# A two-layer graph attention with experts: where head 0 of each layer starts, and how the second layer's first shift rows reach all partitions

**Trace summary.** How to read it: one execution, slowest core, us unless ns; L and a number is a source line. 1 busy time by engine, 2 the same in 40 slices (tenths; PEclk the granted TensorE clock), 3 DMA queues, 4 the chain that set the end, 5 groups by cost and what they waited for, 6 DMA issues and landing times. The chain is left out here.

```text
span 1511.3 us, 24068 instructions
## 1 busy us (share of the span) xinstructions
PE 1265.2 (84%) x7020; PEld 1118.7 (74%) x7021; DVE 901.6 (60%) x1706; ACT 509.4 (34%) x1008; POOL 591.1 (39%) x483
## 2 busy tenths in 40 slices
PE   5877777879998597879999993887899999999960
PEld 3433335569998386669999993887899999999960
DVE  5888888968885795547775551333343444444445
ACT  5777871157772285321211110111111111111110
POOL 4000000000000000660017756889887763547885
PEclk9999999989999889979999996999999999999985
DMA  5577200201100100882349957666766653545558
GB/s 197 202 293 293 111 2 21 70 1 36 36 0 1 69 3 16 263 291 95 124 159 397 341 190 245 211 218 214 226 221 211 205 187 117 181 157 173 175 196 280
DMA packets 100775, 242.87 MB, mean 161 GB/s; under 512 B 11681, under 2 KB 45355, under 8 KB 99948
## 3 DMA queue, kind: packets, MB, share of 16 engines
q1 hardware_dynamic: 67532, 137.53, 27.3%
q10 hardware_dynamic: 26784, 73.15, 13.8%
q0 software_dynamic: 6400, 31.46, 6.0%
HBM read 156.32 MB, written 85.78 MB: 160 GB/s over the span
## 5 line engine op out<-in xcount | busy, mean ns | idle before, releaser
L1447 POOL TENSOR_TENSOR w_lo<-raw,w_hi 128x768 fp32r<-128x768 f32 x162 | 301.1, 1859 | 176.4 <-PE banks L1605 94.8
L1605 PE MATMUL banks<-w_hi,x_hi 128*128 (+1 forms) x828 | 294.7, 356 | 51.6 <-POOL w_lo L1447 51.6
L1744 ACT CAST x_hi<-banks 128x384 fp32r<-128x384 f32 x140 | 67.3, 481 | 644.1 <-issue 193.0
L1605 PE MATMUL banks<-w_hi,x_lo 128*128 (+1 forms) x828 | 283.1, 342 | 0.0
L1605 PE MATMUL banks<-w_lo,x_hi 128*128 (+1 forms) x828 | 282.5, 341 | 0.0
L851 PE MATMUL banks_a<-h,weights 128*128 128x194 f32 (+1 forms) x1200 | 185.2, 316 | 27.1 <-DVE weights L995 26.5
L851 PEld LDWEIGHTS banks_a<-h,weights 128*128 128x128 f32 x1200 | 182.7, 195 | 33.3 <-DVE weights L995 28.6
L1605 PEld LDWEIGHTS banks<-w_hi,x_hi 128*128 128x128 f32 x828 | 160.4, 194 | 53.2 <-issue 53.2
L1605 PEld LDWEIGHTS banks<-w_lo,x_hi 128*128 128x128 f32 x828 | 160.2, 193 | 0.0
L1605 PEld LDWEIGHTS banks<-w_hi,x_lo 128*128 128x128 f32 x828 | 159.3, 192 | 0.0
L1431 POOL TENSOR_SCALAR w_hi<-raw 128x768 fp32r<-128x768 f32 x162 | 144.7, 893 | 8.1 <-DMA raw<-in_sWu 8.1
(11 more groups left out here) (243 smaller groups left out, 2119.0 us busy)
## 6 DMA issues: line engine op xcount, KB each, us to landing
list_dram<-h SPq DMA_DIRECT2D x5, 4608.0 KB, 13.8
x_row<-list_dram ACTq DMA_DIRECT2D x52, 384.0 KB, 3.7
raw<-in_gWg SPq DMA_DIRECT2D x96, 192.0 KB, 2.6
raw<-in_gWu SPq DMA_DIRECT2D x96, 192.0 KB, 3.1
raw<-in_gWd SPq DMA_DIRECT2D x48, 384.0 KB, 3.3
y_dram<-y ACTq DMA_DIRECT2D x48, 384.0 KB, 2.9
y_dram<-h SPq DMA_DIRECT2D x5, 1536.0 KB, 17.2
shift_rows<-shift_dram SPq DMA_DIRECT2D x6, 1280.0 KB, 5.8
```

Source lines behind the costliest of these rows:

```text
L1447: nc.gpsimd.tensor_tensor(w_lo[:, b, q * D:(q + 1) * D], r, hi.bitcast(F32), ALU.subtract).then_inc(piece_cut, 1)
L1605: last = nc.tensor.matmul(ps[:, 0:I], rows[b][:, k, :], piece(buffer, w, k, which * I, I), start=(k == 0 and m == 0), stop=(k == KD - 1 an ...
L1744: nc.scalar.copy(x_hi[b][:, 3 * part:3 * part + 3, :], ps_x[:, 0:I]).then_inc(x_hi_ready, 1)
```

**Old kernel.**

| | before |
|---|---|
| time, median of 3 (lowest, highest) | 1507.14 us (1506.5, 1512.32) |
| profiled execution: time, span | 1513.0 us, 1511.3 us |
| PE busy | 1265.2 us, 84% of the span |
| DVE busy | 901.6 us, 60% |
| ACT busy | 509.4 us, 34% |
| L986 DVE `upper`, mean of one | 1518 ns |
| head 0 of layer one: first products | 323.58 us from the start |
| head 0 of layer two: first products | 531.81 us from the start |

**Task.**

```python
def gat_conv(x, src, dst, W, a_src, a_dst, bias, H, C, n):   # layer 1: H=4, C=192; layer 2: H=2, C=96
    h = (x @ W).reshape(n, H, C)
    s_src = (h * a_src).sum(-1)
    s_dst = (h * a_dst).sum(-1)
    e = jax.nn.leaky_relu(s_src[src] + s_dst[dst], NEG_SLOPE)
    emax = jax.ops.segment_max(e, dst, num_segments=n)
    ee = jnp.exp(e - emax[dst])
    denom = jax.ops.segment_sum(ee, dst, num_segments=n)
    alpha = ee / denom[dst]
    out = jax.ops.segment_sum(alpha[:, :, None] * h[src], dst, num_segments=n)
    return out.reshape(n, H * C) + bias
...
out1 = gat_conv(x_norm, src, dst, W1, a_src1, a_dst1, b1, H1, C1, N)
out2 = gat_conv(out1, src, dst, W2, a_src2, a_dst2, b2, H2, C2, N)
combined = jnp.concatenate([x, out2], axis=-1)
return combined @ Wu + bu          # behind it: a residual, a norm and 16 experts with 4 chosen per row
```

**Modification.** In layer one the first two steps of head 0 (low branch, larger branch, exponential) stand ahead of the second pair's shifts on ScalarE and VectorE, and their weighing stands between the reductions of heads 2 and 3. Head 3's maxima use the PSUM banks of head 2, and on TensorE the turn of the second pair's shifts stands behind step 1 of head 0. In layer two 20 products of a shift column, broadcast, with the identity put head 0's two shift rows into PSUM in all partitions; ScalarE copies one row and VectorE the other to SBUF. The DMA's broadcast remains for head 1; the turn of the shifts for it stands behind the second half of tile 7 on TensorE, and ScalarE's copy of it ahead of head 0's first low part. The diff, cut to its core:

```diff
-        one = Layer(1, H1, C1, (5, 5, 5, 0), (7, 7))
-        two = Layer(2, H2, C2, (1, 4), (7,))
+        one = Layer(1, H1, C1, (5, 5, 5, 5), (7, 7))
+        two = Layer(2, H2, C2, (1, 4), (3,))
-                            if h < 2 and L is two:
-                                sp.wait_ge(one.bound_ready, (h + H1 - 1) * T)
-                            if h % 2 == 1:
+                            if L is two and h == 0:
+                                continue
+                            if L is two:
+                                sp.wait_ge(one.bound_ready, H1 * T)
+                            elif h % 2 == 1:
                                 sp.wait_ge(L.rows_in[0], (h // 2 + 1) * 16)
...
@@ -736,7 +741,9 @@
                 def low_part(L, h, s):
 
                     n = h * T + s
-                    if s == 0:
+                    if s == 0 and L is two and h == 0:
+                        act.wait_ge(low_row_out, 1)
+                    elif s == 0:
                         act.wait_ge(L.rows_in[h % 2], (h // 2 + 1) * 16)
-                def attend(L, extra):
+                def raise_e(L, n):
+                    act.wait_ge(L.bound_ready, n + 1)
+                    w = weights[n % T % RING]
+                    nc.scalar.activation(w[:, 0:NODES], w[:, 0:NODES], ACT.Exp).then_inc(L.exp_ready, 1)
+
+                def attend(L, extra, raised=0):
                     total = L.heads * T
-                    for n in range(2):
-                        low_part(L, 0, n)
                     for n in range(total):
                         h, s = n // T, n % T
                         if s == 2 and h >= 1:
@@ -770,9 +780,8 @@
                                 work(t)
                         if n + 2 < total:
                             low_part(L, (n + 2) // T, (n + 2) % T)
-                        act.wait_ge(L.bound_ready, n + 1)
-                        w = weights[s % RING]
-                        nc.scalar.activation(w[:, 0:NODES], w[:, 0:NODES], ACT.Exp).then_inc(L.exp_ready, 1)
+                        if n >= raised:
+                            raise_e(L, n)
                     divide(L, L.heads - 1)
 
                 act.wait_ge(shift_found, 1)
@@ -781,8 +790,12 @@
                     take_x0(t)
                     if t == 4:
                         shifts_home(one, 0)
+                for n in range(2):
+                    low_part(one, 0, n)
+                for n in range(2):
+                    raise_e(one, n)
                 shifts_home(one, 1)
-                attend(one, {})
+                attend(one, {}, raised=2)
                 for t in range(T):
                     b = t % 2
                     act.wait_ge(turned, t + 1)
@@ -795,7 +808,12 @@
                 act.wait_ge(projected, T)
                 normalise(EARLY_TILES)
                 take_x0(EARLY_TILES)
+                act.wait_ge(rows_made, 1)
+                nc.scalar.copy(shift_rows[0][:, 1, 0:NODES], banks[:, 3:6, :].rearrange("p b c -> p (b c)")[:, 0:NODES])\
+                    .then_inc(low_row_out, 1)
                 shifts_home(two, 0)
+                for n in range(2):
+                    low_part(two, 0, n)
                 attend(two, {0: [(normalise, EARLY_TILES + 1)], 5: [(take_x0, EARLY_TILES + 1)],
                              9: [(normalise, EARLY_TILES + 2)], 14: [(take_x0, EARLY_TILES + 2)]})
...
+
+                def spread_first():
+
+
+                    pe.wait_ge(two.shifts_ready, 1)
+                    for which, first in ((1, 3), (0, 6)):
+                        for t in range(T):
+                            bank = (first + t // 4 - 1) % 7 + 1
+                            last = nc.tensor.matmul(banks[:, bank, (t % 4) * P:(t % 4 + 1) * P],
+                                                    two.shifts[:, 0, which, t:t + 1].to_broadcast([P, P]), ident[:, :],
+                                                    start=True, stop=True, skip_group_check=True)
+                        last.then_inc(rows_made, 1)
 
                 def attend(L, extra):
                     for h in range(L.heads):
@@ -853,6 +883,8 @@
                                                         start=(s == 0 and j % L.per_bank == 0), stop=(s == T - 1),
                                                         skip_group_check=True)
                             last.then_inc(L.weights_used, 1)
+                            if L is one and n == 1:
+                                turn_shifts(one, 1)
                             for tile, parts in extra.get(n, ()):
                                 if parts is None:
                                     turn_x0(tile)
@@ -907,7 +939,6 @@
                 pe.wait_ge(x0_out, EARLY_TILES)
                 pe.wait_ge(u_added, 2 * EARLY_TILES)
                 turn_best(one, 3)
-                turn_shifts(one, 1)
                 attend(one, {})
                 for t in range(T + 1):
                     if t < T:
@@ -920,9 +951,11 @@
                 upper(t, range(0, KD))
                 for h in range(H2):
                     turn_best(two, h)
-                turn_shifts(two, 0)
+                spread_first()
                 pe.wait_ge(two.top_ready, 1)
                 upper(t, range(KD, 2 * KD))
+                pe.wait_ge(low_row_out, 1)
+                turn_shifts(two, 0)
                 extra = {}
                 for at, t in ((1, EARLY_TILES + 1), (10, EARLY_TILES + 2)):
                     extra[at] = [(t, None)]
...
@@ -1006,11 +1039,8 @@
                         last = nc.vector.reciprocal(L.rden[h % 2][:, first:first + L.per_bank], sums[:, :, L.width])
                     last.then_inc(L.inverse_ready, 1)
 
-                def attend(L, extra):
+                def attend(L, extra, weighed=0):
                     total = L.heads * T
-                    dve.wait_ge(L.rows_in[0], 16)
-                    upper(L, 0)
-                    upper(L, 1)
                     for n in range(total):
                         h, s = n // T, n % T
                         if s == 2 and h >= 1:
@@ -1019,7 +1049,8 @@
                             if (n + 2) % T == 0:
                                 dve.wait_ge(L.rows_in[(h + 1) % 2], ((h + 1) // 2 + 1) * 16)
                             upper(L, n + 2)
-                        weigh(L, n)
+                        if n >= weighed:
+                            weigh(L, n)
                         if n in extra:
                             add_upper(extra[n])
                     invert(L, L.heads - 1)
@@ -1046,12 +1077,17 @@
                             reduce_best(one, 2 * (p - 1) + s // 4)
                         if p >= 1 and s == 5:
                             find_shifts(one, p - 1)
+                dve.wait_ge(one.rows_in[0], 16)
+                upper(one, 0)
+                upper(one, 1)
                 for m in range(2 * EARLY_TILES - 2, 2 * EARLY_TILES):
                     add_upper(m)
                 reduce_best(one, H1 - 2)
+                weigh(one, 0)
                 reduce_best(one, H1 - 1)
+                weigh(one, 1)
                 find_shifts(one, one.pairs - 1)
-                attend(one, {})
+                attend(one, {}, weighed=2)
 
                 dve.wait_ge(a2_in, 32)
                 dve.wait_ge(h2_set, 1)
@@ -1082,6 +1118,14 @@
                 for h in range(H2):
                     reduce_best(two, h)
                 find_shifts(two, 0)
+                dve.wait_ge(rows_made, 2)
+                nc.vector.tensor_copy(shift_rows[0][:, 0, 0:8 * P],
+                                      banks[:, 6:8, :].rearrange("p b c -> p (b c)"))
+                nc.vector.tensor_copy(shift_rows[0][:, 0, 8 * P:NODES], banks[:, 1, 0:NODES - 8 * P])\
+                    .then_inc(high_row_out, 1)
+                dve.wait_ge(high_row_out, 1)
+                upper(two, 0)
+                upper(two, 1)
                 for m in range(2):
```

More of the change, by code:

```diff
@@ L619, in graph_attention @@
         x0_out = sem("x0_out_a")
+        rows_made = sem("rows_made")
+        low_row_out = sem("low_row_out")
+        high_row_out = sem("high_row_out")
         u_ready = sem("u_ready_a")
```

**After the run.** The kernel needs nearly the same time, 0.40% more.

Over 19 executions of each, the changed kernel took 1512.83 us (1507.23 to 1518.29) and the kernel before 1507.44 (1502.08 to 1513.07): ratio 1.0040, 95% interval 1.0025 to 1.0055. In a second comparison, twelve executions of the changed kernel gave 1.0019, interval 1.0005 to 1.0034. The profiled execution took 1518.29 us, its span 1516.6.

A forecast was written before the change was run, and what follows sets the result against it. The prediction held that only the two attention layers' starts, where TensorE idles, move the end: 1.6 to 4.2 us gained in layer one less about 2 lost in layer two, about 1 net, likeliest 1506 us, range 1501.5 to 1510.

The forecast's parts named there:

- the gain in layer one: Start of layer one's head 0: two steps prepared during the last maxima gain 4.2 us, or about 1.6 at the lower clock.
- Layer two's first bias: Layer two, head 0: the first bias waits for TensorE's queue, not the DMA, and starts near 526, about 2 us later.
- Layer two's loss of about 2 us: Start of layer two: the DMA's round trip is exchanged for TensorE's queue, which loses about 2 us.
- Layer one's start: Layer one, head 0: step 0 starts near 314.2 and step 2 at 328.6, where before it started near 332.8.
- the smaller of the two cases: Layer one: 7.5 us of new idle time brings the lower clock again, so about 1.6 us is gained instead of 4.2.
- The other side: Layer one's step 0 also at the lower clock, its gain vanishing, layer two losing 4: 1511 us; slower had chance 0.03.
- The band for no change beyond 0.5%: Whole kernel: a time within 0.5% of the kernel before, chance 0.91.
- the likeliest case: Whole kernel: 1506 us, from about 1 us net gained over both layers' starts.
- the range: Whole kernel: the time was forecast to lie from 1501.5 to 1510 us.

**Why the prediction was wrong.**

**The main cause.** The changed kernel is slower because, in layer two, ScalarE's first bias of head 0 (its first low branch) waits behind the copy of the turned shifts, which only head 1 needs, and TensorE reaches that turn behind 20 identity products and half a tile. Between the shifts and the first products 19.9 and 19.0 us pass in two traces of the changed kernel; with the DMA's round trip it was 17.1 and 17.6. With that one copy moved behind head 0's first steps and all else of the change kept, it is 15.8 us. The whole kernel with that move took 1511.37 us beside 1511.47 for the kernel before, ratio 1.0001 (0.9982 to 1.0019), where the change as made gave 1.0040 (1.0025 to 1.0055) and, in a second comparison, 1.0019 (1.0005 to 1.0034). With the experts' stage left out of all three, the changed kernel took 617.25 us against 614.71 for the kernel before, and 614.01 with the copy moved: there the change costs 2.5 us, and the copy's place costs 3.2. The prediction had this wait, and put it at about 2 us; what it had wrong is the gain in layer one that was to outweigh it. ScalarE took its instructions in order here: the repeated row lay ready at 520.7 us, and the bias that needed it began at 526.3. The Trainium skill's page "TensorE: Matmul & The Clock Gate" (section "Architectural detail", the paragraph on engine queue depths) calls ScalarE's and VectorE's queues strictly first in, first out; the trace agrees, with the 5.46 us that ScalarE stood before that copy.

**Layer two's first bias: right in the first trace.** Forecast near 526, about 2 us later; it came at 526.32, before at 524.12. The 20 products and the half tile ahead of it were forecast at 7 and 3.9 us and took 7.32 and 4.04. In second traces of both kernels the products took 6.36 us, and the bias came 10.8 us after the shifts instead of 9.9, only 0.9 later.

**Layer two's loss of about 2 us: 1.9 and 3.4.** From the shifts to the experts' stage the first traces gave 86.6 us before and 90.0 after, the second ones 86.9 and 88.8. What was missed behind the bias is that two additions into the accumulated rows (1.01 us on VectorE), done during the DMA's round trip before, now stand between the second bound (VectorE's larger branch) and the first weighing: from first bias to first products 8.2 us instead of 7.7. The products of the first two steps then took 7.67 us instead of 7.01. With the 2.3 us of the bias, counted from the shifts, these make up the 3.4.

**Layer one's start: right, but its gain does not last.** Two steps of head 0 were to run ahead of the second pair's shifts, which was to gain 4.2 us, or 1.6 if the idle time behind them brought the lower clock. Step 0 was forecast at 314.2 and started at 314.69, step 2 at 328.6 and started at 329.01, and then took 5.3 us, as at the lower clock: the smaller of the two cases. At the end of layer one 2.4 us were left (152.96 us from the first turn of head 2's maxima, before it was 155.33). The step that failed is the addition of this gain to the sum as if it reached the end: 1.6 to 4.2 us gained less 2 lost was to leave 1 us, and in the first trace of the changed kernel 0.6 of the gain was left where the loss of 3.4 begins. With layer one's part alone, 0.05 us were left at the experts' stage in the trace, and the kernel took 1510.51 us beside 1511.47, ratio 0.9989 (0.9967 to 1.0010). The gain was spent at the turns of layer two's maxima (the transposes on TensorE ahead of the shifts). These are stretches of the changed kernel and then of the kernel before, with the granted clock third from the right:

```profile
500.20:504.40 4.20, 4.11 (x12) 2.20 (x12) 4.20 (x12) 0.00 (x0) 0.00 (x0) 1.00 0.00 0
504.40:507.80 3.40, 0.01 (x1) 0.01 (x1) 3.36 (x11) 0.00 (x0) 0.00 (x0) 0.83 0.00 0
507.80:512.40 4.60, 4.52 (x20) 4.12 (x20) 3.05 (x5) 0.00 (x0) 0.00 (x0) 0.50 0.01 4
```

```profile
502.00:509.60 7.60, 5.80 (x12) 3.02 (x12) 7.56 (x23) 0.00 (x0) 0.00 (x0) 0.78 0.00 0
509.62:512.40 2.78, 2.62 (x20) 2.15 (x20) 2.78 (x4) 0.00 (x0) 0.00 (x0) 1.00 0.00 0
```

In the changed kernel half a tile of `x0 @ Wu` runs at 2.4 GHz (4.11 us), TensorE is idle for 3.4 us, and the turns run at 1.2 GHz (4.53 us). In the kernel before the half tile had started at the lower clock (5.80 us, granted clock 0.50 from 503.5 to 505.0), the idle time was 1.7 us, and the turns ran at 2.4 GHz (2.74 us). In a second trace of the changed kernel they took 2.74 us as well, behind a half tile of 5.65, and 2.2 us of the gain were left at layer two's shifts instead of 0.6; against the loss of 1.9 that left nothing either (291.4 us to the experts' stage, before 291.6). Of the six traces of kernels with layer one's part, four have the half tile at 4.11 us and the turns at 4.53, and two have 5.6 and 2.74; all five without it have 5.80 and turns at the full clock.

**The rest of the difference stays open.** The medians of the whole kernels lie 5.4 us apart in one comparison (ratio 1.0040, 1.0025 to 1.0055) and 3.0 us in another (1.0019, 1.0005 to 1.0034); 2.5 us would be a ratio of 1.0017. The two intervals overlap, from 1.0025 to 1.0034, above that. Even the 2.5 us may be too much for the whole kernel: in the trace of the kernel before without the experts' stage, the DMA's round trip took 8.0 us, in the two traces of the whole one 9.4 and 9.9, and two pairs of whole traces put the experts' stage 2.8 us later in one and 0.2 earlier in the other. The experts' stage, with the same instructions, lasted from 903.6 to 912.0 us in eight traces: 910.0 and 903.6 in the kernel before, 912.0 and 908.8 in the changed one. With the kernel before started 3.4 us later in layer two, that stage lasted 905.7 us, inside that range, so a later start by itself is not seen to lengthen it; and that kernel took 1511.37 us beside 1511.47 (ratio 1.0002, 0.9983 to 1.0022), so a start as late as the changed kernel's did not show in the whole time. Whether the change lengthens that stage a little, or its spread made up the remainder, these runs do not settle.

**The other side as forecast.** 1511 us was named as the strongest case on the slower side, with step 0 of layer one at the lower clock. Step 0 ran at the full clock; the loss came from layer two, and from a lower clock 190 us further on. The band for no change beyond 0.5%, to which the likeliest case belonged, holds the measured 0.4%; the range, which ended at 1510, did not hold 1512.83.

**What to carry to other kernels.**

When a round trip through memory is replaced by work on engines, follow each engine's order up to the first instruction that uses the result: a small copy for a later consumer, put ahead of it in the same queue, can wait longer than the round trip did. A gain of 2 us in one stage of a long program is a gain only if it is still there at the last stage's start. Where a stage spreads by 8 us from trace to trace, leave it out to measure changes of 3 us ahead of it: here the ranges of five executions without it, of the kernel before and of the changed one, do not meet, where nineteen of each whole kernel put the ratio between 1.0025 and 1.0055. Then read a trace of the shortened kernel too, since a part that stayed may run differently in it: here the round trip by DMA took 1.4 to 1.9 us less.

**What the runs showed of the hardware that was not expected.**

- The same changed kernel turned layer two's maxima in 4.53 us in one execution and in 2.74 in another, with 3.44 and 1.90 us of idle TensorE ahead; the two traces reach the experts' stage 2.8 us apart. The Trainium skill's page "TensorE: Matmul & The Clock Gate" (section "Part 1: The HAM clock gate") says that the activity is looked at in windows that run freely and do not restart with the kernel, so that the point of change varies from run to run; the two traces agree with that.
- The round trip by DMA, from the shifts to the first bias, took 9.4 and 9.9 us in two traces of the kernel before and 8.0 us in that of the kernel before without the experts' stage (514.67 to 522.71), where the read back was issued 1.3 us after the store instead of 2.8 and 3.1; the engines' way in its place took 10.8 to 11.7 us.
- In one comparison nine executions of the whole kernel before spread by 10.8 us (1502.77 to 1513.56), and five of it without the experts' stage by 0.8 us.
